# A graph attention layer: VectorE's place numbers and fourteen tiles' reciprocals moved to another place, LayerNorm's roots used one batch later

### What does this kernel compute?

```python
hf = nfeat @ W_fc;  h = hf.reshape(N, 8, 16)
el = einsum('nhd,hd->nh', h, attn_l);  er = einsum('nhd,hd->nh', h, attn_r)
e = leaky_relu(el[src] + er[dst], 0.2)
m = segment_max(e, dst);  ex = exp(e - m[dst])
a = ex / segment_sum(ex, dst)[dst]
gat = segment_sum(a[:, :, None] * h[src], dst).reshape(N, 128) + bias
sfeat = hf / (indeg + 1)[:, None]
h_e = segment_sum(efeat @ W_e + b_e, dst) / maximum(indeg, 1)[:, None]
out = layernorm(x + gat + sfeat + h_e)
```

### Which lines change?

Four moves, with the same arithmetic. In the last macro the place numbers are read, and the reciprocals of the softmax sums of the first 14 tiles are formed, ahead of the exponents. The rest of the early tiles (14 to 34) get theirs behind `attended(1)`. ScalarE's `norm` and VectorE's `norm_scalars` of a batch come one batch later in their lists; those of the last batch come behind the loop.

```diff
@@ ScalarE
                     stage_skip(b + 2)
                     turned_edges(b + 2)
                 root(b)
-                norm(b)
+                if b > 0:
+                    norm(b - 1)
+            norm(NEB - 1)
@@ VectorE, the last macros
                 add_in(u - 1, ks)
+                if u == NM - 1:
+                    gs = columns(ENG.DVE, gtab, u, MC, GMAX)
+                    head_scales(0, FIRST_TILES)
                 exponents_at(u, u % RING, soft)
                 exponents_sloped(soft)
                 exponents_below(soft)
                 exponents_clipped(soft)
-                gs = columns(ENG.DVE, gtab, u, MC, GMAX)
+                if u < NM - 1:
+                    gs = columns(ENG.DVE, gtab, u, MC, GMAX)
@@ VectorE, behind the last macro
             node_scales(FIRST_TILES, EARLY)
-            head_scales(0, EARLY)
             attended(0)
             attended(1)
+            head_scales(FIRST_TILES, EARLY)
             mean_edges(2)
@@ VectorE, the batches
                 if b + 3 < NEB:
                     mean_edges(b + 3)
                     attended(b + 3)
-                norm_scalars(b)
+                if b > 0:
+                    norm_scalars(b - 1)
+            norm_scalars(NEB - 1)
```

### What did one profiled run look like?

The page is one execution under the profiler, slowest core; times in us unless marked ns, Lnnn a source line. Parts: engine busy times, 40 slices in busy tenths (PEclk is TensorE's granted clock), DMA queues, the critical chain, the costliest instruction groups (busy, mean ns, idle before and its releaser), DMA issues.

```text
span 1087.2 us, 32419 instructions
## 1 busy us (share of the span) xinstructions
PE 810.2 (75%) x8180; PEld 682.3 (63%) x8181; DVE 713.6 (66%) x2568; ACT 519.0 (48%) x2350; POOL 767.0 (71%) x824
## 2 busy tenths in 40 slices
PE   5657776967868766967877777868778677776885
PEld 5646665746756655746666666756667666665774
DVE  4885674856756755756756675756657566666797
ACT  3664443535444533544544444545445344544466
POOL 6777777777777777777777777777777777777001
PEclk8857787776867877776877878786867778787998
DMA  8454453443534444443534444443544444344743
GB/s 213 135 135 117 114 130 98 113 118 94 135 96 114 116 110 119 107 122 95 128 100 108 123 104 123 104 127 94 130 101 115 113 102 128 97 123 105 188 109 102
DMA packets 179794, 127.88 MB, mean 118 GB/s; under 512 B 27718, under 2 KB 167014, under 8 KB 179638
## 3 DMA queue, kind: packets, MB, share of 16 engines
q1 hardware_dynamic: 151222, 70.01, 23.1%
q0 software_dynamic: 25248, 54.90, 21.7%
q10 hardware_dynamic: 3168, 1.57, 0.5%
HBM read 119.77 MB, written 6.60 MB: 116 GB/s over the span
## 4 chain that ended last, share of the span: by engine, by line
POOL 41%; issue 30%; PE 11%; DVE 7%; DMA 4%; ACT 3%; POOLq 2%; DVEq 1%; ACTq 0%; SPq 0%
POOL G L493 40%; PE ps_pair L662 6%; DMA G<-node_table,srcT 3%; PE ps_t L606 2%; POOLq L516 2%; DVE rows L1294 2%; PE ps_st L691 1%; ACT el_now L882 1%; ACT ST L869 1%; POOL rows L504 1%; DVE halves L1366 1%; DMA G<-x,srcT 1%; DVE acc L1353 1%; DVE acc L1360 1%; DVEq L365 1%
## 5 line engine op out<-in xcount | busy, mean ns | idle before, releaser
L493 POOL DMA_INDIRECT G<-node_table,srcT x766 | 728.7, 951 | 233.6 <-issue 225.4
L662 PE MATMUL ps_pair<-rows,S 128*128 128x265 f32 x1632 | 466.1, 453 | 0.0
L662 PEld LDWEIGHTS ps_pair<-rows,S 128*128 128x128 f32 x1632 | 372.0, 232 | 81.1 <-issue 0.2
L869 ACT ACTIVATE ST<-ps_st 128x1024 bf16<-128x1024 bf16 x104 | 105.4, 1017 | 264.2 <-PE ps_st L691 248.5
L606 PE MATMUL ps_t<-nodes,ST 128*128 128x16 bf16 x2496 | 79.3, 190 | 150.2 <-issue 147.7
L1294 DVE TENSOR_TENSOR rows<-G,ps_e 128x128 f32<-128x128 f32 x832 | 171.4, 279 | 25.8 <-ACT ps_e L905 19.7
L882 ACT ACTIVATE el_now<-G 128x8 f32 x832 | 94.3, 201 | 188.0 <-POOLq L486 184.3
L606 PEld LDWEIGHTS ps_t<-nodes,ST 128*128 128x128 bf16 x2496 | 74.9, 102 | 159.2 <-issue 158.7
L1163 DVE TENSOR_TENSOR Sb<-ps_e,dlocT 128x2048 bf16<-128x2048 f32 x52 | 118.6, 2280 | 0.3 <-DVE rows L1156 0.3
L1171 DVE TENSOR_TENSOR acc<-acc,ps_pair 128x265 f32 x104 | 44.8, 431 | 84.1 <-issue 74.6
L876 ACT ACTIVATE nodes<-er_parts 128x24 f32 x832 | 99.5, 231 | 0.0
(11 more groups left out here) (280 smaller groups left out, 841.9 us busy)
## 6 DMA issues: line engine op xcount, KB each, us to landing
rows<-edge_attr SPq DMA_DIRECT2D x832, 64.0 KB
G<-node_table,srcT POOLq DMA_INDIRECT x766
node_table<-acc SPq DMA_DIRECT2D x12, 272.0 KB
out<-acc SPq DMA_DIRECT2D x6, 448.0 KB
G<-x SPq DMA_DIRECT2D x4, 448.0 KB, 5.9
G<-node_table SPq DMA_DIRECT2D x4, 448.0 KB, 7.1
acc<-x ACTq DMA_DIRECT2D x6, 256.0 KB, 7.0
acc<-x SPq DMA_DIRECT2D x6, 256.0 KB, 8.1
```

What stands on the lines that cost most here:

```text
L493: nc.gpsimd.indirect_dma_start(out=place, out_offset=None, in_=table, in_offset=bass.IndirectOffsetOnAxis(ap=srcT[:, t:t + 1], axis=0)).th ...
L662: nc.tensor.matmul(o, S[:, r, c, :], rows[:, r, c, 0:ROW], start=c == 0, stop=True, skip_group_check=True).then_inc(columns_summed, 1)
L869: nc.scalar.activation(ST[:, h * (MC // 2):(h + 1) * (MC // 2), :].rearrange("p c n -> p (c n)"), ps_st[h][:, :].bitcast(BF16), ACT.Copy). ...
```

### What were the times without the change?

| what | value |
|---|---|
| time, median of 3 runs | 1088.36 us (1087.45 to 1088.68) |
| time of the profiled execution | 1089.04 us |
| its span | 1087.2 us |
| busy: PE, DVE, ACT, POOL | 810.2, 713.6, 519.0, 767.0 us |
| DVE busy in 1036 to 1042, 1054 to 1060, 1072 to 1076, 1076 to 1080 | 5.86, 5.90, 2.16, 3.53 us |
| last sums of edges (TensorE, L633) end | 1040.33 |
| TensorE's products for batch 0 (L752) end | 1045.02 |
| VectorE's `merge` of batches 0, 1, 5, 6 starts | 1046.91, 1052.37, 1074.09, 1078.02 |
| last store is issued | 1083.75 |

### What was predicted before the run?

Only the tail, some 57 of 1,087 us, changes: VectorE paces it to batch 4, then ScalarE and VectorE alternate waits. Last norm 2.6 us earlier, stores take back 0.5: 2.1 us less, 1086.3 us (range 1085.2 to 1087.7).

### Faster or slower?

The kernel needs nearly the same time, 0.16% less.

| | before | with the change |
|---|---|---|
| time, median | 1088.54 us (1086.18 to 1090.01, 20 runs) | 1086.71 us (1083.69 to 1088.89, 20 runs) |
| ratio | | 0.9984, 95% interval 0.9976 to 0.9991 |
| time of the profiled execution, and its span | 1089.04, 1087.2 us | 1083.86, 1082.0 us |

In time that is 1.7 us less, with an interval from 1.0 to 2.6 us. The two profiled spans differ by more, 5.2 us, and most of that isn't the change: VectorE's sums of the last macro but one, the last work ahead of the first moved instruction, start at 1027.61 us before and at 1023.71 us after. So the tails are compared from this moment, called the anchor.

What follows compares the result with a forecast made beforehand.

Steps and rivals of the forecast that it cites:

- The place numbers: Last macro, behind the exponents: read in VectorE's idle time, they leave about 0.2 of 1.13 us; 0.9 us won.
- The 14 reciprocals moved ahead of the exponents: Last macro: 0.86 us of work fits VectorE's idle time, shortening the later 1.91 us by about as much.
- The bound by TensorE: Batch 0's merge: about 1.7 us earlier, at 1045.2, just behind TensorE's unmoved products (1045.02); no more can be won.
- Batch 0's scalars: First round of batches on VectorE: they leave this round, which saves another 0.3 us.
- Batch 6's merge and the last norm: End of the batches: merge 3.7 us earlier; two norms in a row give back 1.1 us; norm about 2.6 us earlier.
- The last stores: End of the kernel: batch 5's store, now close to the last ones, takes back some 0.5 us.

Runs made afterwards that it cites:

- the later roots alone: Kernel before the change, with only `norm` and `norm_scalars` one batch later and the last macro as before: ratio 1.0004 (0.9995 to 1.0013).

### Why the prediction held, and where it was off

The forecast was 1086.3 us, 2.1 us less than before; measured were 1.7 us less (1.0 to 2.6). **The main cause of the gain is the move in the last macro**: the place numbers and 14 tiles' reciprocals stand in a time in which VectorE waited for TensorE. With that half of the change alone, norms and their scalars left in their old places, the kernel took 0.9982 of the time before (0.9971 to 0.9992), and the tail, from VectorE's sums of the last macro but one to the end, was 1.87 us shorter. With the later roots alone it took 1.0004 (0.9995 to 1.0013).

- **The place numbers: right, a little too small.** The forecast read the gap of 1.13 us behind the exponents as the reading of place numbers, and kept 0.2 us of it. All of it went: VectorE's next instruction starts at 1028.05, before the last step of the exponents ends at 1028.08. Where the reading stands now, 0.96 us of idle time has appeared.
- **The 14 reciprocals moved ahead of the exponents: they fit as forecast, and gave a little less.** The forecast was that they fit into the time in which VectorE waited for TensorE. The exponents start 3.17 us behind the sums of the last macro but one in both kernels. It was close, by 0.09 us. The later reciprocals were to shrink by about the 0.86 us of the moved ones; they took 0.71 us less (1.20 for 1.91).
- **The bound by TensorE: right.** The forecast had batch 0's merge (the addition of TensorE's products to its seven tiles) 1.7 us earlier, just behind those products, which don't move. Measured from the sums of the last macro but one, it is 1.84 us earlier and waits 0.33 us for them.
- **Batch 0's scalars (reciprocal of the root, and mean) left out of the first round: 0.3 us forecast, 0.12 us measured.** From batch 0's merge to batch 1's it was 5.46 us before and 5.34 us after (1046.51 less 1041.17). The two small instructions overlap the end of the scaling in front of them, so less than their 0.3 us was on the path.
- **Batch 6's merge and the last norm: right in size, with some luck.** The forecast was that VectorE's waits for roots, 1.80 us the longest, give way to a wait of 0.4 us for TensorE, and that two norms in a row at the end take 1.1 us back: merge 3.7 and last norm 2.6 us earlier. Measured were 3.67 and 2.61, with a wait of 0.53 us for TensorE. The place numbers gave more and the scalars less than forecast, by nearly the same amount; that these cancel is luck.
- **The last stores: right in kind, wrong in size, and this is the step that missed.** The forecast gave 0.5 us back because batch 5's store comes close to the last ones. It is 1.31 us: the last store is issued 0.50 us behind the last norm for 0.03, and takes 4.29 us to the end for 3.45. With batch 5's store left out, the last store went out 0.02 us behind the norm and was done 2.70 us later, so that store is the cause. With the change the DMA engines move bytes without a pause from 1076.6 to 1080.2 us, first those of batch 5; before, they stood idle from 1082.4 to 1083.8, ahead of all bytes of batch 6. The Trainium skill, "DMA: Bandwidth & Descriptors", section "Queues, rings and completion order", says that each DMA engine consumes a ring's descriptors in order; these stores, all issued from one queue, agree, with 4.29 us against 2.70.

So the forecast of 2.1 us less amounts to 1.7 us for the moves in the last macro and 0.4 us for the later roots, where the traces show 1.87 us for the first alone and 0.57 us lost when the second is added to it (tails of 57.72 and 58.29 us). The ratios of these two kernels, 0.9982 and 0.9984, don't tell them apart; that the second half costs something rests on one profile of each, that it gains nothing on its own rests on the times too. The second half isn't useless: with batch 5's norm alone put back ahead of batch 6's, the kernel took 0.9969 of the time before (0.9959 to 0.9978; the whole change 0.9976 to 0.9991), with a tail 3.15 us shorter than before, for 1.30 us with the whole change. Its gain was there, and the order of the last two norms and stores gave it away.

### What carries over to other kernels?

A wait of an engine is a place for work of its own list, if that work ends before the wait does: compare the lengths first, and check afterwards that the waiting instruction starts where it did. When a stage is put one round later to break a wait, the last round gets two of them in a row; look at the end of the list separately, and let the last but one go in its old place. Count the end of a kernel to the landing of the last store, not to the last computation: a store that moves next to the last ones delays them, here by 1.31 us.

### What did the hardware show that was not expected?

The queue's issue of a store takes longer right behind the issue of a large one: 0.56 and 0.94 us for the first two parts of batch 6 where batch 5's store of 448 KB was issued 0.43 us ahead, for 0.37 and 0.32 us where it was issued 2.17 us or more ahead, or left out. The kernel with the later roots alone shows the same 0.56 and 0.94 us. That the large store is still moving isn't enough: with batch 5's norm put back, the DMA engines were still 0.94 busy with earlier bytes from 1078.64 to 1079.01 us, while the first part was issued, and that took 0.37 us. Loads show it too: before the change the queue issued four of 448 KB one behind the other from 1027.36 us, in 0.37, 0.56, 0.56 and 1.67 us.

Sixteen place numbers read into registers cost VectorE's list 0.96 us at their new place, shown by no busy row, only as idle time that ends by "issue".
